# A perceiver layer on one core: the attention probabilities transposed by a DMA in fp16 halves

## What was changed

The probabilities aren't transposed by TensorE through PSUM and then split. They are scaled and split first, where they lie: ScalarE writes the high half and VectorE the low half, side by side, into `weighed` (128 x 1024 fp16). One transposing DMA on SyncE's queue per unit then writes all eight 128 x 128 blocks into `pt`, which has four places (`TURNS`). The scores run three units ahead of the product in place of two (`LEAD`). ScalarE waits for the transpose of unit v - 2 before it writes the high half of unit v. SyncE's instructions for the 128 transposes are unrolled. The context loads move from SyncE's queue to GpSimd's, the first two ahead of everything else there, the third once three of its five weights have been split, and the rest behind the fifth. The buffer `ext` moves into memory that is shared with `prob`, `weighed` and `pt`, and the arena grows from 29 x 1024 to 30368 words.

```diff
@@ -199,6 +199,8 @@
 
     X, XN, xt_hi, xt_lo = s["X"], s["XN"], s["xt_hi"], s["xt_lo"]
     LT = SEQ_TILES
+    LEAD = 3
+    TURNS = 4
 
     raw_w = arena.take([2, KD, D])
     qt_hi = arena.take([KD, TOK], F16)
@@ -208,14 +210,14 @@
     t_hi, t_lo, n_hi, n_lo = (arena.take([2 * KD, CHUNK], F16) for _ in range(4))
     at_pt = arena.at
     prob = arena.take([2, CHUNK])
-    pt_hi = arena.take([2 * 4, P], F16)
-    pt_lo = arena.take([2 * 4, P], F16)
+    weighed = arena.take([2, 2 * CHUNK], F16)
+    pt = arena.take([TURNS * 8, P], F16)
     again = Arena(arena.tensor, arena.words)
     again.at = at_pt
     ext_hi = again.take([KD, SEQ], F16)
     ext_lo = again.take([KD, SEQ], F16)
+    ext = again.take([2, SEQ])
     arena.at = max(arena.at, again.at)
-    ext = arena.take([2, SEQ])
     xb = arena.take([KD])
     xb_cols = arena.take([KD])
     xb_hi = arena.take([KD], F16)
@@ -260,13 +262,19 @@
 
     def steps(engine, slot):
 
-        for j in range(-2, PAIR):
+        for j in range(-LEAD, PAIR):
             slot(0, j)
         with engine.Fori(1, PAIRS - 1) as i:
             for j in range(PAIR):
                 slot(i, j)
         for j in range(PAIR + 1):
             slot(PAIRS - 1, j)
+
+    def within_turns(i, place):
+
+        if not within(i, place):
+            return None
+        return 16 * (PAIR // TURNS * i + place // TURNS + 1)
 
     def split_piece(i, place):
 
@@ -295,24 +304,16 @@
             sp.dma_start(raw_w[:, 1, :, :], t["wxn"]).then_inc(sem["wxn_in"], 16)
             sp.dma_start(xb[:, :], t["xb"]).then_inc(sem["xb_in"], 16)
 
-            def rows(name, i):
-                if isinstance(i, int):
-                    return t[name][i]
-                return t[name][bass.ds(i, 1), :, :, :].rearrange("a p k m -> (a p) k m")
-
-            def chunk(i, parity):
-                sp.dma_start(ctx_t[:, parity, :, :], rows("ctx_t", i)).then_inc(sem[f"ct_in{parity}"], 16)
...
-            chunk(0, 0)
-            chunk(1, 1)
             for n in range(2):
                 sp.wait_ge(sem["wx_lo"], KD * (n + 1))
                 sp.dma_start(raw_w[:, n, :, :], t["w5"][n]).then_inc(sem[f"raw_in{n}"], 16)
-            with sp.Fori(1, PAIRS) as i:
-                for parity in range(2):
-                    for part in ("ct_hi", "ct_lo", "cn_hi", "cn_lo"):
-                        sp.wait_ge(sem[part], (2 * i + parity - 1) * KD)
-                    chunk(2 * i + parity, parity)
+            for v in range(UNITS):
+                m, turn = v % 2, v % TURNS
+                sp.wait_ge(sem["p_hi"], v + 1)
+                sp.wait_ge(sem["p_lo"], v + 1)
+                wait(sp, sem["av"], v - TURNS + 1)
+                sp.dma_start_transpose(pt[:, 8 * turn:8 * turn + 8, :], weighed[:, m, :])\
+                    .then_inc(sem[f"pt_in{turn}"], 16)
 
             sp.wait_ge(sem["zero"], 1)
             for n in range(EXPERTS * CAP // P):
@@ -321,12 +322,21 @@
 
         @block.gpsimd
         def _(pool):
+            def chunk(i):
+                if i >= 2:
+                    for part in ("ct_hi", "ct_lo", "cn_hi", "cn_lo"):
+                        pool.wait_ge(sem[part], (i - 1) * KD)
+                pool.dma_start(ctx_t[:, i % 2, :, :], t["ctx_t"][i]).then_inc(sem[f"ct_in{i % 2}"], 16)
+                pool.dma_start(ctx_n[:, i % 2, :, :], t["ctx_n"][i]).then_inc(sem[f"cn_in{i % 2}"], 16)
+            chunk(0)
+            chunk(1)
             pool.memset(zeros, 0.0).then_inc(sem["zero"], 1)
             pool.wait_ge(sem["xt_psum"], TILES)
             pool.memset(acc[:, :, :], 0.0).then_inc(sem["acc_init"], 1)
 
             for n in range(N_W):
                 if n == 3:
+                    chunk(2)
                     pool.wait_ge(sem["exb_psum"], BATCH)
                 raw = raw_w[:, n % 2, :, :]
                 if n < 2:
@@ -342,6 +352,8 @@
                 if n + 2 < N_W:
                     pool.wait_ge(sem["w_l"], n + 1)
                     pool.dma_start(raw, t["w5"][n + 2]).then_inc(sem[f"raw_late{n % 2}"], 16)
+            for i in range(3, BATCH * CHUNKS):
+                chunk(i)
 
         @block.scalar
         def _(act):
@@ -406,28 +418,27 @@
             act.wait_ge(sem["init"], 2)
 
             def slot(i, j):
-                if within(i, j + 2 + LT):
-                    t_high(*split_piece(i, j + 2))
+                if within(i, j + LEAD + LT):
+                    t_high(*split_piece(i, j + LEAD))
                 if within(i, j) and within(i, j + LT):
                     n_high(*split_piece(i, j))
-                v = PAIR * i + j + 1
-                if within(i, j + 1):
-                    m = (j + 1) % 2
-                    act.wait_ge(sem["pt_psum"], v + 1)
-                    wait(act, sem["av"], v - 1)
-                    act.activation(pt_hi[:, 4 * m:4 * m + 4, :], tp[2 + m][:, :, :], ACT.Copy,
-                                   scale=P_SCALE).then_inc(sem["pt_hi"], 1)
-                v = PAIR * i + j + 2
-                if within(i, j + 2):
-                    m, q, new = (j + 2) % 2, (j + 2) % 4, (j + 2) // LT % 2
+                v = PAIR * i + j + LEAD
+                if within(i, j + LEAD):
+                    m, q = (j + LEAD) % 2, (j + LEAD) % 4
                     act.wait_ge(sem["drop"], v + 1)
                     wait(act, sem["acc"], v - 3)
                     wait(act, sem["total"], v - 3)
                     act.activation(alpha[:, q:q + 1], drop[:, q:q + 1], ACT.Exp).then_inc(sem["alpha"], 1)
                     act.wait_ge(sem["nbias"], v + 1)
-                    wait(act, sem["pt_psum"], v - 1)
+                    wait(act, sem["p_lo"], v - 1)
                     act.activation(prob[:, m, :], bank[m][:, :], ACT.Exp, bias=nbias[:, q:q + 1],
                                    accum_out=rows[:, q:q + 1]).then_inc(sem["prob"], 1)
+                    act.wait_ge(sem["prob"], v + 1)
+                    turned = within_turns(i, j + LEAD - 2)
+                    if turned is not None:
+                        act.wait_ge(sem[f"pt_in{(j + LEAD - 2) % TURNS}"], turned)
+                    act.activation(weighed[:, m, 0:CHUNK], prob[:, m, :], ACT.Copy,
+                                   scale=P_SCALE).then_inc(sem["p_hi"], 1)
                 if at_end(i) and j == 3:
                     norm_root(act, s, sem, batch_tiles(0), BATCH)
                 if at_end(i) and j in (6, 7):
@@ -563,14 +574,21 @@
                     dve.scalar_tensor_tensor(out=total[:, c], in0=total[:, c], scalar=alpha[:, q:q + 1],
                                              in1=rows[:, q:q + 1], op0=ALU.mult, op1=ALU.add)\
                        .then_inc(sem["total"], 1)
-                if within(i, j + 2 + LT):
-                    t_low(*split_piece(i, j + 2))
+                v = PAIR * i + j + LEAD - 1
+                if within(i, j + LEAD - 1):
+                    m = (j + LEAD - 1) % 2
+                    dve.wait_ge(sem["p_hi"], v + 1)
+                    dve.scalar_tensor_tensor(out=weighed[:, m, CHUNK:2 * CHUNK], in0=prob[:, m, :],
+                                             scalar=P_SCALE, in1=weighed[:, m, 0:CHUNK],
+                                             op0=ALU.mult, op1=ALU.subtract).then_inc(sem["p_lo"], 1)
+                if within(i, j + LEAD + LT):
+                    t_low(*split_piece(i, j + LEAD))
                 if within(i, j) and within(i, j + LT):
                     n_low(*split_piece(i, j))
-                v = PAIR * i + j + 2
-                if within(i, j + 2):
-                    m, q, new = (j + 2) % 2, (j + 2) % 4, (j + 2) // LT % 2
-                    c = cell(i, j + 2)
+                v = PAIR * i + j + LEAD
+                if within(i, j + LEAD):
+                    m, q, new = (j + LEAD) % 2, (j + LEAD) % 4, (j + LEAD) // LT % 2
+                    c = cell(i, j + LEAD)
                     dve.wait_ge(sem["score"], v + 1)
                     dve.reduce_max(cmax[:, q:q + 1], bank[m][:, :], AX).then_inc(sem["cmax"], 1)
                     dve.wait_ge(sem["cmax"], v + 1)
@@ -582,13 +600,6 @@
                     wait(dve, sem["alpha"], v - 3)
                     dve.tensor_tensor(drop[:, q:q + 1], ms[1 - new][:, c], ms[new][:, c], ALU.subtract)\
                        .then_inc(sem["drop"], 1)
-                v = PAIR * i + j + 1
-                if within(i, j + 1):
-                    m = (j + 1) % 2
-                    dve.wait_ge(sem["pt_hi"], v + 1)
-                    dve.scalar_tensor_tensor(out=pt_lo[:, 4 * m:4 * m + 4, :], in0=tp[2 + m][:, :, :],
-                                             scalar=P_SCALE, in1=pt_hi[:, 4 * m:4 * m + 4, :],
-                                             op0=ALU.mult, op1=ALU.subtract).then_inc(sem["pt_lo"], 1)
                 if at_end(i):
                     finish(j)
             steps(dve, slot)
@@ -637,38 +648,29 @@
             pe.wait_ge(sem["q_lo"], KD)
 
             def slot(i, j):
-                v = PAIR * i + j + 2
```

(40 more changed lines are left out.)

## The computation

```python
ex = jnp.einsum('bld,ed->ble', ix, W) + b            # ix = layernorm(x)
eother = jnp.einsum('bld,ed->ble', iother, W) + b    # iother = ctx_1024
scores = jnp.einsum('bld,bmd->blm', ex, eother)
attn = jax.nn.softmax(scores, axis=-1)
aligned = jnp.einsum('blm,bmd->bld', attn, iother)
x = x + aligned
```

## Baseline

| | |
|---|---|
| time, median of 3 runs | 1407.72 us |
| span of the profiled execution | 1406.3 us |
| TensorE matmul busy | 1305.3 us (93%) |
| TensorE weight loads busy | 720.5 us (51%) |
| VectorE busy | 1000.1 us (71%) |
| ScalarE busy | 669.2 us (48%) |
| GpSimd busy | 194.3 us (14%) |
| fp32 transposes of line 660 (PE) | 512, 77.0 us busy |
| PSUM to high half, line 418 (ScalarE) | 128, 76.4 us busy |
| PSUM to low half, line 589 (VectorE) | 128, 87.7 us busy |
| DMA | 173.12 MB, mean 123 GB/s |

### Profiler output for the unedited kernel

The page is one execution under the profiler, slowest core; times in us unless marked ns, Lnnn a source line. Parts: engine busy times, 40 slices in busy tenths (PEclk is TensorE's granted clock), DMA queues, the critical chain, the costliest instruction groups (busy, mean ns, idle before and its releaser), DMA issues. The chain is left out here.

```text
span 1406.3 us, 23749 instructions
## 1 busy us (share of the span) xinstructions
PE 1305.3 (93%) x8012; PEld 720.5 (51%) x8012; DVE 1000.1 (71%) x1969; ACT 669.2 (48%) x1397; POOL 194.3 (14%) x129
## 2 busy tenths in 40 slices
PE   6579999999999999999999978887859999999998
PEld 3234554455445544544454534443346776676674
DVE  6858666677666767666766777888888666575666
ACT  4324444444444444444444432344346766666672
POOL 1951000000000000000000015533054000000013
PEclk9889999999999999999999988998879999999999
DMA  7211312223131322213134040000057665566654
GB/s 301 105 45 60 121 62 117 92 87 119 60 119 60 119 80 99 116 63 119 60 119 179 1 162 1 1 2 1 1 210 270 261 221 202 220 246 246 246 195 135
DMA packets 35502, 173.12 MB, mean 123 GB/s; under 512 B 5975, under 2 KB 6487, under 8 KB 18048
## 3 DMA queue, kind: packets, MB, share of 16 engines
q1 hardware_dynamic: 32464, 162.21, 30.6%
q0 software_dynamic: 2992, 10.30, 2.1%
HBM read 159.58 MB, written 14.16 MB: 124 GB/s over the span
## 5 line engine op out<-in xcount | busy, mean ns | idle before, releaser
L72 PE MATMUL bank<-arena_sb 128*128 128x512 f16 (+3 forms) x1872 | 637.7, 343 | 5.6 <-DVE arena_sb L1005 2.4
L74 PE MATMUL bank<-arena_sb 128*128 128x512 f16 (+3 forms) x1872 | 637.6, 342 | 0.0
L73 PE MATMUL bank<-arena_sb 128*128 128x512 f16 (+3 forms) x1872 | 637.6, 342 | 0.0
L74 PEld LDWEIGHTS bank<-arena_sb 128*128 128x128 f16 (+1 forms) x1872 | 182.8, 98 | 156.8
L72 PEld LDWEIGHTS bank<-arena_sb 128*128 128x128 f16 (+1 forms) x1872 | 182.6, 98 | 152.6 <-issue 8.3
L73 PEld LDWEIGHTS bank<-arena_sb 128*128 128x128 f16 (+1 forms) x1872 | 182.7, 98 | 142.9
L418 ACT ACTIVATE arena_sb<-bank 128x512 f16<-128x512 f32 x128 | 76.4, 597 | 318.7 <-PE bank L660 318.7
L558 DVE SCALAR_TENSOR_TENSOR XN_sb<-XN_sb,arena_sb,bank 128x512 f32 (+1 forms) x128 | 95.5, 746 | 126.8 <-PE bank L74 126.8
L1695 DVE SCALAR_TENSOR_TENSOR arena_sb<-arena_sb 128x512 f16<-128x512 f32 x256 | 158.0, 686 | 14.2 <-ACT arena_sb L1554 7.5
L787 POOL TENSOR_TENSOR arena_sb<-arena_sb 128x256 f32<-128x256 f32 x32 | 34.5, 1108 | 731.3 <-DMA arena_sb<-q_sin 716.8
L575 DVE TENSOR_REDUCE arena_sb<-bank 128x1 f32<-128x512 f32 x128 | 88.4, 691 | 48.8 <-PE bank L74 48.7
(11 more groups left out here) (197 smaller groups left out, 1337.8 us busy)
## 6 DMA issues: line engine op xcount, KB each, us to landing
arena_sb<-fc SPq DMA_DIRECT2D x64, 1024.0 KB, 4.9
arena_sb<-ctx_t SPq DMA_DIRECT2D x32, 1024.0 KB, 4.8
arena_sb<-ctx_n SPq DMA_DIRECT2D x32, 1024.0 KB, 6.8
disp<-arena_sb SPq DMA_DIRECT2D x16, 256.0 KB, 8.8
arena_sb<-disp SPq DMA_DIRECT2D x7, 512.0 KB, 5.7
expert_out<-arena_sb SPq DMA_DIRECT2D x7, 512.0 KB, 3.3
arena_sb<-w POOLq DMA_DIRECT2D x3, 1024.0 KB, 5.2
arena_sb<-w SPq DMA_DIRECT2D x2, 1024.0 KB, 8.5
```

The costliest lines, as they stand in the source:

```text
L72: pe.matmul(out, left_hi, right_hi, start=first, stop=False)
L73: pe.matmul(out, left_hi, right_lo, start=False, stop=False)
L74: return pe.matmul(out, left_lo, right_hi, start=False, stop=last)
```

## Expected

The prediction took TensorE to bound the cross-attention, busy for all of a 100 us stretch. It summed 1407.7 - 55 (transposes removed) + 7 (given back) = 1360 us, range 1345 to 1480 us.

## On the chip

New time over old: 0.9743, so faster.

The changed kernel takes 1370.47 us (median of 4 runs, 1368.42 to 1373.4), against 1407.01 us for the kernel before (median of 4 runs, 1398.48 to 1408.1). The ratio is 0.9743, with a 95% interval of 0.9709 to 0.9778: 36.5 us faster. The profiled execution has a span of 1371.6 us.

What follows compares the result with a forecast made beforehand.

Steps and rivals of the forecast that it cites:

- The price of a transpose: Cross-attention loop: taking four fp32 transposes off TensorE saves 0.43 to 0.44 us a unit, 55 us over 128 units.
- the DMA would hide: Cross-attention loop: with scores three units ahead, transposing DMA latency up to about 8 us is hidden; a transpose takes 4 us.
- a rate below one transpose in 5.2 us: Cross-attention loop: the only transposing DMA speed that would show, since slots there last 5.2 us.
- The limit of about 8 us: Cross-attention loop: ScalarE wants a transpose's buffer again some 8 us after issue, so latency up to that is hidden.
- The case on the slower side: Cross-attention loop: short DMA pieces make a unit take 6.5 us, so all 128 follow the DMA: 1523 us; slower 0.34.
- What was given back: Around the loop: 5 to 8 us lost to unhidden transposes in first and last units and to early context loads.
- context loads on a queue of their own: Kernel start: these loads start beside those of x and the first weights; part of the 5 to 8 us given back.
- a transpose that nothing hides: First and last units of cross-attention: each waits for its transposing DMA; part of the 5 to 8 us given back.

## Afterwards

### Why the prediction was right on direction and range, and 10 us too low

**The main cause.** The change took four fp32 transposes per unit (one tile of queries against one chunk of the context, 128 in all) off TensorE, which is the engine that bounds the loop of the cross-attention. The loop, from the first to the last of its 128 sums, went from 707.7 to 651.2 us, 56.5 us or 0.44 us a unit. With four transposes of a constant put back on TensorE, and all else as changed, the loop took 706.2 us and the kernel 1425.16 us: the loop's gain is the time of these instructions on TensorE's path and nothing else of size.

**The price of a transpose was right.** The forecast read 0.43 to 0.44 us from the distance of two matmul starts around the four transposes, and made 55 us of it for 128 units. It is 56.5 us. The records' own durations, 77.0 us for the 512 transposes, would have said too much, since they overlap with their neighbours.

**That the DMA would hide was right, but its rate was a guess.** The forecast took 4 us for a transpose of 256 KB, from a third of a load's rate, for which it had no row, and held that up to about 8 us would be hidden, and that only a rate below one transpose in 5.2 us could show. The transposes landed in 3.1 us (median), 6.5 us at most beside context loads, and TensorE is busy for all of the loop. The limit of about 8 us came out as well: where 16 stores of zeros ran beside one transpose and it landed after 14.8 us, ScalarE waited 6.3 us for it, so 8.5 us were hidden. The case on the slower side, a unit of 6.5 us, didn't come about; its 1523 us also lay above the range that the forecast gave, which ended at 1480. The direction hung on this rate, which no row could show, and the forecast gave the slower side 0.34; that the transposes landed even faster than the 4 us was luck. In 20 us without other traffic the transposes used 24.5% of the 16 DMA engines for 0.93 MB, some 190 GB/s (0.93 MB / 4.9 us); the context loads, 10.49 MB at 29.1% of 100 us, ran at 360 GB/s. A transposed byte costs the engines about twice a copied one here. The Trainium skill, in "Advanced Engine Details and Errata", X-Bar Transpose (TRN2), says that transposing DMAs are as fast as regular ones, with 350 to 400 GB/s expected; for this shape, eight blocks of 128 x 128 in one DMA, the measurement decides otherwise. At half the speed it is still hidden in the changed kernel, so nothing in its time hangs on this.

**What was given back was mis-sized: 5 to 8 us forecast, 21.8 us measured.** This is the step that failed: the term for what the change costs around the loop. It has three parts of size, read from the profiled executions.

- *The head, 8.5 us.* The forecast named the cause, context loads on a queue of their own beside those of x and the first weights, but took it for small. Issued at 1.3 to 3.6 us on GpSimd's queue, where they used to stand behind x and the first weights on SyncE's, the 4 MB shared the DMA engines with what TensorE needs first, and its first transposes began at 15.7 us in place of 9.0. With the first two chunks held until the weights had landed, the queries ended at 86.2 us in place of 95.9 (87.4 before the change), and the kernel took 1357.66 us.
- *The fill, 9.4 us.* From the end of the queries to the first sum (VectorE's first addition of a unit's product) it took 29.1 us in place of 19.7. The forecast counted only a transpose that nothing hides. It left out that GpSimd splits the last two weights of the next block in just this stretch, and that VectorE's passes between two operands in SBUF then take up to 4.5 us in place of 0.7. The chain to the first sum became longer, by one more round of scores and softmax, and it runs where VectorE is slowest. With these splits held back in both kernels the stretch was 16.6 us in the changed one and 11.6 in the one before: 5.0 us are the longer chain itself, 4.4 us its meeting with GpSimd. With the scores only two units ahead of the product the stretch was 26.0 us, but the kernel took 1374.9 us.
- *The end, 3.2 us.* The forecast didn't see that 16 stores of zeros, which the barrier waits for, now stand behind the last transpose on SyncE's queue; they used to stand behind the last context load, 55 us before the last sum. They are issued at 770.9 to 781.2 us, around the last sum at 776.2; before it was 749.8 to 760.0 us, with the last sum at 814.8. With the stores on GpSimd's queue and the first context loads held as above, the stretch behind the last sum went from 8.7 to 5.6 us, as before the change, but the stores then held up a transpose inside the loop, and that kernel took 1365.91 us, 8 us more than the same kernel without this move; about 5.5 of its profiled execution's loss is in the loop, the rest mostly in retention and experts, which the move doesn't touch.

The sum by what was measured: -56.5 + 8.5 + 9.4 + 3.2 + 0.7 = -34.7 us, from a span of 1406.3 to one of 1371.6. By the medians it is 36.5 us, from 1407.01 to 1370.47, where 1360 was forecast.

### What to carry to other kernels

Price an instruction that leaves a pipelined engine by the distance between the starts on either side of it, and multiply only where that engine has no idle time; here this held to 3%. Then look at each queue that gains or loses work and ask what stands behind, ahead of and beside it at the start and the end of the loop: here a loop that improved by 56.5 us lost 21.8 us around it, and one wait in front of two early loads won 9.7 us of that back. A transfer that is hidden in steady state is still exposed where a burst of other transfers fills the DMA engines.

### What the runs showed of the hardware that was not expected

GpSimd slows VectorE only in some instructions: with the last two weight splits moved out of the fill, VectorE's busy time there fell from 23.82 us to 9.81 us. VectorE's timeline in the fill of the changed kernel:

```profile
103.72 4.54 DVE L461 TENSOR_TENSOR arena_sb<-arena_sb 128x512 f16<-128x512 f32 x1
108.18 0.68 DVE L593 TENSOR_REDUCE arena_sb<-bank 128x1 f32<-128x512 f32 x1
108.90 0.27 DVE L595 TENSOR_SCALAR arena_sb<-arena_sb 128x1 f32<-128x1 f32 x1
109.21 2.56 DVE L598 TENSOR_TENSOR arena_sb<-arena_sb 128x1 f32<-128x1 f32 x1
111.69 0.15 DVE L601 TENSOR_TENSOR arena_sb<-arena_sb 128x1 f32<-128x1 f32 x1
```

and GpSimd's at the same time:

```profile
103.34 4.38 POOL L350 TENSOR_TENSOR w_lo_sb<-arena_sb,w_hi_sb 128x2048 f16<-128x2048 f32 x1
107.69 5.79 POOL L346 TENSOR_SCALAR arena_sb<-arena_sb 128x2048 f32<-128x2048 f32 x1
113.55 2.32 POOL L348 CAST w_hi_sb<-arena_sb 128x2048 f16<-128x2048 f32 x1
```

The maximum over PSUM (line 593) keeps its 0.68 us in the middle of a GpSimd pass, and the operation of line 595 its 0.27 us. Of those with two operands in SBUF the first two take 4.54 and 2.56 us, the second of them on a single column, for which 0.16 us is usual; the third, line 601, takes its usual 0.15 us although the same GpSimd pass still runs. The Trainium skill, in "GPSIMD Engine Reference", Specifications, says that GpSimd shares its SBUF interfaces with VectorE and contends with VectorE instructions that have two SBUF inputs. The trace agrees for the first two, as 2.56 us for one column is waiting and not work; the third shows that not every such instruction waits, and what decides it was not tried.

A transposing DMA of 256 KB occupies SyncE's queue for 1.23 us, lands in 3.1 us, and is cut into pieces under 512 B: the page counts 141143 such packets in place of 5975, some 1056 for each of the 128 transposes. In the kernel whose stores of zeros ran beside them, one took 14.8 us.

Retention and experts, the same code in all these kernels, took 579.4 to 587.9 us in the profiled executions. In the fastest of them the granted clock early in retention was higher (0.92 and 1.00 in two stretches of 50 us, against 0.85 and 0.93 in the changed kernel). What decides it was not tried; a difference of a few us between two medians here has to be read from the stretch that the edit touches.
